# A titans-style attention kernel on Trainium2: TensorE's order within a head rearranged, and two score tiles put in one bank

## The chip, the cores and the metric

The kernel runs on one core of a Trainium2 chip. The metric is device time in microseconds of one execution; before the change it is 1196.02 us, the median of 3 runs (1195.2 to 1196.84). The core has TensorE (PE; its weight loads are shown apart as PEld), VectorE (DVE), ScalarE (ACT), GpSimd (POOL) and SyncE (SP), which issues most of the transfers. TensorE writes to PSUM, eight banks of 512 float32 columns on 128 partitions.

## The reference, cut to what matters

Two layers. The first (a gated recurrence and a binarized feed-forward network) isn't touched. The second has an attention part with a memory of two matrices per head, 8 batches x 8 heads, chunks of 64 rows, and a feed-forward part that sends each row to one of 8 experts:

```
keys, values = split(ss @ w_kv)                   # per head, 512 x 128
loss(ws, k, lr, v) = sum(mean((silu(k @ w0) @ w1 - v) ** 2) * lr)   # per chunk
surprise = -grad(loss)                            # for w0 and w1, each chunk
momentum = scan(mom_gate, surprise); updates = scan(1 - decay, momentum)
x    = q @ (mem_w0 + updates[0])                  # per chunk
vals = silu(x) @ (mem_w1 + updates[1])            # then rmsnorm, gate, @ w_combine
```

The kernel doesn't form the updates. It uses that the update of a chunk is a weighted sum of outer products of earlier rows: `x` is a projection of the input plus du^T times the weighted scores (inputs against queries), and `vals` is w1 times xs plus err^T times the weighted scores (s against xs), where s = silu(keys @ w0), xs = silu(x), err is the prediction minus the values and du the gradient behind the silu.

## The kernel before, in words

`attend` holds this second part. Its heads run as a pipeline: every engine has a hand-written function `step(f, s, z)`, which does the first half of head f (s, err, du, x of xs), the second half of head s = f - 1 (scores of xs, vals, output) and the end of head z = f - 2 (normalising and adding its output to acc). The texts number a pass by f: head 12 is the pass with f = (batch 1, head 4). In batches 2 to 6 each pass also does one block of 128 rows of the expert network (x is that block). `heads` unrolls batches 0 to 2 and 7 and runs batches 3 to 6 in a loop of eight passes per turn, whose last pass is f = (next batch, head 0). Nothing is planned: the order on each engine is the order of the code, and the engines meet in semaphores only. An engine that waits holds all that is behind it.

TensorE's order in a pass (L855 to L945): the projections for s into bank U, for the values into EB, for the queries into QA; the scores of xs (four tiles, `scores`, L836); in block passes the transposition of the block's rows into XB; w1 times s into EB (the prediction; EB then holds err); w1 times xs into VB and the product of the weighted scores with err_t (`apply`, L847); in block passes the expert's first product; the transpositions of err into XB; the product with err into U (for du); the scores of the queries, with the last tile behind the transpositions of du; the projection of x and its apply with du_t into XB; the expert's second product into U; vals times w_out into VB; the sums of squares into QA.

A product of two float32 values is made in one of two ways: `product` takes each operand as two float32r parts (high and low) and does three fast products; a plain float32 `matmul` does the rest. Tiles 0 and 1 of the scores (names yk, s_2) use the first, tiles 2 and 3 (yb, s_sb) the second, as do both applies, the transpositions, w_out and the experts. Tile i of the scores holds 450 - 128 i columns. The four tiles lie in banks 4, 5, 6 and, tile 3, behind tile 1 in bank 5; the order everywhere is `SC_ORDER`, 0, 1, 3, 2, with a signal after tiles 0, 3 and 2. VectorE's `weigh` (L1097) multiplies them with the coefficients cf into p_sb, which serves both halves in turn.

The low parts are made apart: xs_low and err_low on VectorE (L1126, L1171), s_low and qa_low on GpSimd (L1261), the high parts on ScalarE. Before acc can be added (L1138, from VB), GpSimd computes rs, a power (L1270), from VectorE's ms and then rg (L1274). VectorE's order in a pass: ms, xs_low, acc, the block's ids and xf (L1147), weigh for xs, in a batch's first head the copies yk, yb and cf, q_sb twice (L1167, L1169), err_low, du (L1174), weigh for the queries, the expert's output (L1182). ScalarE's: xs and its high part, s and its high part, the tanh, qa and its high part, err and its high part, vals, its square and high part, err_t (L998), the expert's hidden layer (L1002), du_t, the middle part of the square.

Of the kernel before, what the change touches and what calls it, by code (L numbers as in the profile page):

```python
# [11 lines left out]
ALU = mybir.AluOpType  # L12
# [3 lines left out]
P = 128  # L16
# [14 lines left out]
RING = 4  # L31
# [9 lines left out]
SC_BANK = [4, 5, 6, 5]  # L41
SC_COL = [0, 0, 0, 384]
P_COL = [0, 512, 1024, 896]
SC_ORDER = [0, 1, 3, 2]
# [657 lines left out]
def attend(nc, m, a, out):  # L702

    with ExitStack() as ctx:
# [117 lines left out]
        with nc.Block() as block_:  # L822

            @block_.tensor
            def _(pe):
# [9 lines left out]

                def scores(left_2, right_2, left, right, done, tiles=SC_ORDER):  # L836

                    for i in tiles:
                        out = m.bank[SC_BANK[i]][:, SC_COL[i]:SC_COL[i] + QW - P * i]
                        if i < 2:  # L840
# [3 lines left out]
                        if i != 1:  # L844
                            last.then_inc(done, 1)

                def apply(out, rows, made, n):  # L847
                    for i in SC_ORDER:
                        if i != 3:
                            pe.wait_ge(made, SC_BANKS * n + {0: 1, 1: 2, 2: 3}[i])  # L850
# [4 lines left out]
                def step(f, s, z):  # L855
# [12 lines left out]
                    if s is not None:  # L868
# [12 lines left out]
                    if s is not None:  # L881
                        pe.wait_ge(v_acc, k)
                        pe.wait_ge(a_et, k + 1)
                        product(VB[:, 0:QW], [w[:] for w in w1], [part[:] for part in xs_2])
                        apply(VB, err_t, v_p1, k).then_inc(p_v, 1)
                    if x is not None:
                        pe.wait_ge(v_xf, x + 1)
                        pe.wait_ge(a_qa, n + 1)
                        for k4 in range(FB):
                            last = pe.matmul(QA[:, k4 * P:k4 * P + P], w1s[:, k4 * P:k4 * P + P], xf, start=True, stop=True)  # L890
                        last.then_inc(p_h, 1)
                    if f is not None:
# [4 lines left out]
                        last.then_inc(p_et, 1)  # L897
                        pe.wait_ge(v_el, n + 1)
# [6 lines left out]
                        scores(yk, qa_2, yb, qa, p_s0, SC_ORDER[:-1])  # L905
# [4 lines left out]
                        scores(yk, qa_2, yb, qa, p_s0, SC_ORDER[-1:])  # L910
# [559 lines left out]
```

## Time and profile before

| | us |
|---|---|
| median of 3 runs | 1196.02 |
| profiled execution | 1189.44 |
| its span | 1187.6 |
| TensorE busy | 1100.7 (93%) |
| TensorE's weight loads busy | 917.9 (77%) |
| VectorE busy | 720.1 (61%) |
| ScalarE busy | 679.8 (57%) |
| GpSimd busy | 561.9 (47%) |

Times are those of one profiled execution. Matmuls are pipelined: a row's duration is longer than the distance to the next one, so the texts measure TensorE by distances between starts. A weight load normally runs ahead of its matmul, beside the one before. A row of the waits view gives who waited for whom, the total, how often, and the longest.

### The profile page before, as it was taken

The numbers are of one execution on the slowest core, as the hardware profiler recorded it, in microseconds if no ns is written. First come the engines' busy times: TensorE is split into PE (matmuls) and PEld (weight loads), VectorE is DVE, ScalarE is ACT, GpSimd is POOL, SyncE is SP. The second block draws the span as 40 slices with busy tenths as digits, with TensorE's granted clock in tenths as the row PEclk, the third lists the DMA queues.
The fourth block names the chain that finished last, engine by engine and source line by source line (L and its number), as shares of the span: only waits on it lengthen the run. The fifth ranks groups of instructions, "written<-read, shape, count | busy, mean of one in ns | idle before, by whom it ended". The sixth has DMA issues, their size and how long they took to land. (4 is left out here: it accounts for less than half of the span.)

```text
span 1187.6 us, 20255 instructions
## 1 busy us (share of the span) xinstructions
PE 1100.7 (93%) x6649; PEld 917.9 (77%) x6650; DVE 720.1 (61%) x1892; ACT 679.8 (57%) x1369; POOL 561.9 (47%) x571
## 2 busy tenths in 40 slices
PE   4589869999999999999999899998999899999995
PEld 3356547788888888888888788887888788888884
DVE  4488856877655655655555455554555555556785
ACT  4666635566565565655555455554556455556663
POOL 3167753487764434444433343343434343344553
PEclk9888959999999999999999899999999999999998
DMA  9133330000300000000000000000000000002222
GB/s 209 38 89 90 89 115 1 1 21 21 98 24 1 2 16 10 10 10 18 9 10 7 20 8 10 8 9 19 8 8 9 19 8 10 3 5 77 88 88 72
DMA packets 57537, 40.32 MB, mean 34 GB/s; under 512 B 4595, under 2 KB 52061, under 8 KB 57310
## 3 DMA queue, kind: packets, MB, share of 16 engines
q1 hardware_dynamic: 53894, 32.10, 9.9%
q0 software_dynamic: 2304, 4.74, 1.2%
q10 hardware_dynamic: 1248, 2.23, 0.6%
q8 instruction: 61, 1.00, 0.3%
q14 instruction: 30, 0.25, 0.1%
HBM read 21.71 MB, written 15.50 MB: 31 GB/s over the span
## 5 line engine op out<-in xcount | busy, mean ns | idle before, releaser
L1105 DVE TENSOR_TENSOR p_sb<-bank,cf 128x512 f32<-128x512 f32 (+3 forms) x512 | 218.9, 483 | 1.1 <-PE bank L828 1.0
L1286 POOL TENSOR_TENSOR sq_rest<-sq,sq_high 128x450 f32<-128x450 f32 x64 | 67.2, 1050 | 247.1 <-ACT sq_high L995 247.1
L851 PE MATMUL bank<-p_sb,du_t 128*128 128x450 f32 (+3 forms) x512 | 131.1, 399 | 0.0
L851 PE MATMUL bank<-p_sb,err_t 128*128 128x450 f32 (+3 forms) x512 | 130.1, 397 | 0.0
L851 PEld LDWEIGHTS bank<-p_sb,err_t 128*128 128x128 f32 x512 | 85.0, 190 | 40.0 <-DVE p_sb L1105 16.9
L851 PEld LDWEIGHTS bank<-p_sb,du_t 128*128 128x128 f32 x512 | 82.0, 190 | 43.8 <-issue 29.8
L1138 DVE SCALAR_TENSOR_TENSOR acc<-bank,rg,acc 128x128 f32<-128x128 f32 x224 | 62.9, 344 | 84.6 <-POOL rg L1274 84.6
L1290 POOL TENSOR_TENSOR sq_low<-sq_rest,sq_mid 128x450 bf16<-128x450 f32 x64 | 66.6, 1041 | 100.1 <-ACT sq_mid L1012 99.9
L973 ACT ACTIVATE s_sb<-bank 128x512 f32<-128x512 f32 x64 | 38.3, 599 | 108.0 <-PE bank L828 108.0
L967 ACT ACTIVATE xs<-bank 128x450 f32<-128x450 f32 x64 | 35.1, 548 | 109.7 <-PE bank L851 108.5
L1174 DVE SCALAR_TENSOR_TENSOR du<-q_sb,bank 128x512 f32<-128x512 f32 x64 | 44.0, 688 | 87.5 <-PE bank L828 87.5
L1301 POOL DMA_INDIRECT ffn_rows<-xl_all,ids x40 | 45.3, 1132 | 106.6 <-DVE xl_all L1182 106.6
L1261 POOL TENSOR_TENSOR s_low<-s_sb,s_high 128x512 fp32r<-128x512 f32 x64 | 82.5, 1289 | 26.0 <-ACT s_high L975 25.6
L1270 POOL TENSOR_TENSOR rs<-ms,neg_half 128x4 f32<-128x4 f32 x64 | 74.4, 1163 | 34.4 <-DVE ms L1120 33.2
L1182 DVE TENSOR_TENSOR xl_all<-bank,xl_all 128x128 f32<-128x128 f32 x40 | 11.7, 292 | 119.4 <-PE bank L918 119.4
L991 ACT COPY vals<-bank 128x450 f32<-128x450 f32 x64 | 34.3, 536 | 84.7 <-PE bank L851 84.7
L1261 POOL TENSOR_TENSOR qa_low<-qa,qa_high 128x450 fp32r<-128x450 f32 x64 | 74.0, 1157 | 9.3 <-ACT qa_high L982 8.1
L985 ACT COPY err<-bank 128x512 f32<-128x512 f32 x64 | 37.6, 587 | 68.5 <-PE bank L828 68.5
L937 PE MATMUL bank<-w_out,vals 128*128 128x128 f32 (+1 forms) x512 | 67.6, 275 | 1.9 <-DVE ew L1065 1.0
L473 POOL TENSOR_TENSOR r<-ve,neg_half 128x4 f32<-128x4 f32 (+1 forms) x24 | 35.4, 1473 | 69.9 <-DVE ve L642 44.9
L937 PEld LDWEIGHTS bank<-w_out,vals 128*128 128x128 f32 (+1 forms) x512 | 59.9, 179 | 2.7 <-DVE ew L1065 1.4
L1009 ACT COPY du_t<-bank 128x512 f32<-128x512 f32 x64 | 37.6, 587 | 34.8 <-PE bank L908 34.6
(304 smaller groups left out, 3193.0 us busy)
## 6 DMA issues: line engine op xcount, KB each, us to landing
x<-in_L_attn_inputs SPq DMA_DIRECT2D x16, 256.0 KB, 3.1
rows<-sorted_rows SPq DMA_DIRECT2D x40, 64.5 KB, 1.8
sorted_rows<-xl_all SPq DMA_DIRECT2D x1, 2064.0 KB, 14.7
x_rows<-x SPq DMA_DIRECT2D x8, 256.0 KB, 2.4
xn_rows<-xn SPq DMA_DIRECT2D x8, 256.0 KB, 2.4
xl_all<-xl SPq DMA_DIRECT2D x8, 256.0 KB, 3.4
ew<-in_L_ffn_w SPq DMA_DIRECT2D x8, 256.0 KB, 4.2
attn_out<-acc SPq DMA_DIRECT2D x7, 256.0 KB, 2.0
```

The source lines that it names most:

```text
L851: last = pe.matmul(out[:, P * i:QW], rows[:, i, :], p_sb[:, P_COL[i]:P_COL[i] + QW - P * i], start=False, stop=True, skip_group_check=True)
L937: pe.matmul(VB[0:r, t * P:t * P + P], vals[:, t * P:t * P + r], m.w_out[:, s[1], :], start=True, stop=True)
L973: nc.scalar.activation(s_sb[h % 2][:], U[:], ACT.Silu).then_inc(a_s, 1)
L985: nc.scalar.copy(err[:], EB[:]).then_inc(a_err, 1)
L1105: last = nc.vector.tensor_tensor(dst, src, w, ALU.mult)
L1138: last = nc.vector.scalar_tensor_tensor(sums, o, g, sums, ALU.mult, ALU.add)
L1174: nc.vector.scalar_tensor_tensor(du[:], q_sb[:], 0.5, U[:], ALU.mult, ALU.mult).then_inc(v_du, 1)
L1261: nc.gpsimd.tensor_tensor(parts[1][:], whole[:], parts[0][:], ALU.subtract).then_inc(done, 1)
L1270: nc.gpsimd.tensor_tensor(rs[:], ms[:], m.neg_half[:, 0:T], ALU.pow).then_inc(g_rs, 1)
L1286: nc.gpsimd.tensor_tensor(sq_rest[:], sq[:], sq_3[0][:], ALU.subtract).then_inc(g_rest, 1)
L1290: nc.gpsimd.tensor_tensor(sq_3[2][:], sq_rest[:], sq_3[1][:], ALU.subtract).then_inc(g_lo, 1)
L1301: nc.gpsimd.indirect_dma_start(m.ffn_rows, bass.IndirectOffsetOnAxis(ids[r][:, 0:1], axis=0), y[r], None).then_inc(s_y[r], 16)
```

## The change

1. The tiles: tile 3 lies in bank 6 behind tile 2, and the order is 0, 1, 2, 3, in two halves, NEAR (0, 1; three float32r products each) and FAR (2, 3; float32). Signals come after tiles 0, 1 and 3.
2. TensorE: after the near scores of xs comes w1 times xs, then w1 times s (the prediction), then the far scores. The block's rows are transposed into QA instead of XB. The transpositions of err come before the apply of vals and the expert's first product. All scores of the queries stand before the transpositions of du. The expert's second product and w_out move ahead of the projection of x and its apply, behind which only the sums of squares are left.
3. ScalarE: err_t ahead of the square of vals. (The last batch's gate rows move ahead of a branch that isn't taken there.)
4. VectorE: weigh in two parts, with the first q_sb and the copies yk between them; xf after the second q_sb.

```diff
-SC_BANK = [4, 5, 6, 5]
-SC_COL = [0, 0, 0, 384]
-P_COL = [0, 512, 1024, 896]
-SC_ORDER = [0, 1, 3, 2]
+SC_BANK = [4, 5, 6, 6]
+SC_COL = [0, 0, 0, 256]
+P_COL = [0, 512, 896, 1152]
+NEAR, FAR = (0, 1), (2, 3)
...
# scores, apply, weigh
-                        if i != 1:
+                        if i != 2:
                             last.then_inc(done, 1)
...
-                        if i != 3:
-                            pe.wait_ge(made, SC_BANKS * n + {0: 1, 1: 2, 2: 3}[i])
+                        pe.wait_ge(made, SC_BANKS * n + min(i + 1, SC_BANKS))
...
# TensorE
-                        scores(s_2[s[1] % 2], xs_2, s_sb[s[1] % 2][:, 2 * P:], xs, p_s1)
-                    if x is not None:
-                        r = s[1] % RING
-                        pe.wait_ge(m.s_rows[r], 16 * (turn(s) + 1))
-                        pe.wait_ge(a_xs, k + 1)
-                        pe.transpose(XB[:, 0:P], m.rows[r][:, 0:D], m.ident[:]).then_inc(p_t, 1)
+                        scores(s_2[s[1] % 2], xs_2, s_sb[s[1] % 2][:, 2 * P:], xs, p_s1, NEAR)
+                        pe.wait_ge(v_acc, k)
+                        product(VB[:, 0:QW], [w[:] for w in w1], [part[:] for part in xs_2])
                     if f is not None:
                         pe.wait_ge(g_sl, n + 1)
                         product(EB[:], [w[:] for w in w1], [part[:] for part in s_2[h % 2]], start=False).then_inc(p_e, 1)
                     if s is not None:
-                        pe.wait_ge(v_acc, k)
-                        pe.wait_ge(a_et, k + 1)
-                        product(VB[:, 0:QW], [w[:] for w in w1], [part[:] for part in xs_2])
-                        apply(VB, err_t, v_p1, k).then_inc(p_v, 1)
+                        scores(s_2[s[1] % 2], xs_2, s_sb[s[1] % 2][:, 2 * P:], xs, p_s1, FAR)
                     if x is not None:
-                        pe.wait_ge(v_xf, x + 1)
+                        r = s[1] % RING
+                        pe.wait_ge(m.s_rows[r], 16 * (turn(s) + 1))
                         pe.wait_ge(a_qa, n + 1)
-                        (the four products of w1s with xf, p_h)
+                        pe.transpose(QA[:, 0:P], m.rows[r][:, 0:D], m.ident[:]).then_inc(p_t, 1)
                     if f is not None:
                         pe.wait_ge(a_err, n + 1)
                         pe.wait_ge(a_xs, n)
                         for t in range(T):
                             last = pe.transpose(XB[:, t * P:t * P + P], err[:, t * P:t * P + P], m.ident[:])
                         last.then_inc(p_et, 1)
+                    if s is not None:
+                        pe.wait_ge(a_et, k + 1)
+                        apply(VB, err_t, v_p1, k, NEAR + FAR).then_inc(p_v, 1)
+                    if x is not None:
+                        pe.wait_ge(v_xf, x + 1)
+                        (the four products of w1s with xf, p_h)
...
-                        scores(yk, qa_2, yb, qa, p_s0, SC_ORDER[:-1])
+                        scores(yk, qa_2, yb, qa, p_s0, NEAR + FAR)
                         (v_du, the transpositions of du, p_dt)
-                        scores(yk, qa_2, yb, qa, p_s0, SC_ORDER[-1:])
-                        pe.wait_ge(a_et, n + 1)
-                        project(XB, m.w_x, f, SHIFT)
-                        pe.wait_ge(a_dt, n + 1)
-                        apply(XB, du_t, v_p0, n).then_inc(p_x, 1)
                     (the expert's second product, p_y; then vals times w_out)
+                    if f is not None:
+                        pe.wait_ge(a_et, n + 1)
+                        project(XB, m.w_x, f, SHIFT)
+                        pe.wait_ge(a_dt, n + 1)
+                        apply(XB, du_t, v_p0, n, NEAR + FAR).then_inc(p_x, 1)
...
# ScalarE, after vals (the same two lines leave the place behind sq_high)
+                    if f is not None:
+                        act.wait_ge(p_et, n + 1)
+                        nc.scalar.copy(err_t[:].rearrange("p t d -> p (t d)"), XB[:]).then_inc(a_et, 1)
...
# VectorE
-                        dve.wait_ge(v_w, x + 1)
-                        dve.wait_ge(p_t, x + 1)
-                        nc.vector.tensor_scalar(xf, XB[:, 0:P], ...).then_inc(v_xf, 1)
                     if s is not None:
                         dve.wait_ge(p_x, k + 1)
-                        weigh(s[1], p_s1, v_p1, k)
+                        weigh(s[1], p_s1, v_p1, k, NEAR)
                     (first head of a batch: yk, yb; then the first q_sb)
+                    if s is not None:
+                        weigh(s[1], p_s1, v_p1, k, FAR)
                     (first head of a batch: cf; then the second q_sb)
+                    if x is not None:
+                        dve.wait_ge(v_w, x + 1)
+                        dve.wait_ge(p_t, x + 1)
+                        nc.vector.tensor_scalar(xf, QA[:, 0:P], ...).then_inc(v_xf, 1)
                     (err_low, du)
-                        weigh(h, p_s0, v_p0, n)
+                        weigh(h, p_s0, v_p0, n, NEAR)
+                        weigh(h, p_s0, v_p0, n, FAR)
```

## Rows read from the trace of the kernel before

**Rows 1.** The page: busy us of each engine, share of the span, instructions.
```profile
PE 1100.7 (93%) x6649; PEld 917.9 (77%) x6650; DVE 720.1 (61%) x1892; ACT 679.8 (57%) x1369; POOL 561.9 (47%) x571
```
**Rows 2.** Stretches: length, busy us per engine, granted clock, DMA. Heads 12, 20, 29, 32, 33.
```profile
344.90:358.61 13.71, 13.71 (x91) 11.68 (x88) 7.72 (x19) 8.27 (x16) 6.09 (x6) 1.00 0.09 25
461.22:476.94 15.72, 15.72 (x107) 13.54 (x105) 8.91 (x24) 9.32 (x19) 6.80 (x7) 1.00 0.04 10
604.65:620.61 15.96, 15.96 (x104) 13.67 (x103) 8.93 (x24) 9.32 (x19) 6.90 (x8) 1.00 0.03 9
652.76:673.49 20.73, 16.17 (x102) 13.62 (x103) 11.72 (x36) 9.31 (x19) 9.19 (x10) 0.96 0.04 12
673.49:691.77 18.28, 18.28 (x102) 15.52 (x103) 6.79 (x15) 9.42 (x19) 4.52 (x5) 0.85 0.06 19
```
**Rows 3.** Waits, 600 to 647.8 us: waiter, releaser, total, times, longest.
```profile
PEld bank L851 <- DVE p_sb L1105: 1.2, 4, 0.4
...
PEld bank L828 <- POOL s_low L1261: 0.6, 3, 0.2
```
**Rows 4.** Timeline of head 29: start, length, engine, line; idle before in brackets.
```profile
605.85 1.05 POOL L1270 TENSOR_TENSOR rs<-ms,neg_half 128x4 f32<-128x4 f32 x1
...
606.74 0.37 PE L828 MATMUL bank<-xs_high,s_high 128*128 128x450 f32 x1
...
608.37 0.27 PE L877 MATMUL bank<-ident,rows 128*128 128x128 f32 x1
...
608.57 0.19 PEld L828 LDWEIGHTS bank<-s_high,w1n_high 128*128 128x128 f32 x1 [0.22 <-POOL s_low L1261]
608.57 0.50 PE L828 MATMUL bank<-s_high,w1n_high 128*128 128x512 f32 x1
...
608.91 0.39 PE L828 MATMUL bank<-s_low,w1n_high 128*128 128x512 f32 x1
...
612.04 0.54 ACT L991 COPY vals<-bank 128x450 f32<-128x450 f32 x1 [1.23 <-PE bank L851]
```
**Rows 5.** Timeline of head 12, from 344.90.
```profile
344.46 0.57 ACT L969 CAST xs_high<-xs 128x450 fp32r<-128x450 f32 x1
...
345.22 0.61 DVE L1126 TENSOR_TENSOR xs_low<-xs,xs_high 128x450 fp32r<-128x450 f32 x1
345.39 1.35 POOL L1270 TENSOR_TENSOR rs<-ms,neg_half 128x4 f32<-128x4 f32 x1 [0.82 <-DVE ms L1120]
...
345.88 0.60 ACT L973 ACTIVATE s_sb<-bank 128x512 f32<-128x512 f32 x1 [0.84 <-PE bank L828]
...
346.98 0.37 PE L828 MATMUL bank<-xs_high,s_high 128*128 128x450 f32 x1
...
347.06 1.12 DVE L1138 SCALAR_TENSOR_TENSOR acc<-bank,rg,acc 128x128 f32<-128x128 f32 x4 [1.22 <-POOL rg L1274]
...
348.05 0.71 PE L843 MATMUL bank<-xs,s_sb 128*128 128x66 f32 x4
...
348.55 0.50 PE L828 MATMUL bank<-s_high,w1n_high 128*128 128x512 f32 x1
...
348.88 0.39 PE L828 MATMUL bank<-s_low,w1n_high 128*128 128x512 f32 x1
...
349.96 2.01 PE L851 MATMUL bank<-p_sb,err_t 128*128 128x450 f32 x8
```
**Rows 6.** Timeline of head 0: third product of the prediction, transpositions of err.
```profile
177.38 0.40 PE L828 MATMUL bank<-s_high,w1n_low 128*128 128x512 f32 x1
...
178.45 0.66 PE L896 MATMUL bank<-ident,err 128*128 128x128 f32 x4 [0.68 <-ACT err L985]
```
**Rows 7.** Timeline of head 10: GpSimd and VectorE.
```profile
322.31 1.16 POOL L1261 TENSOR_TENSOR qa_low<-qa,qa_high 128x450 fp32r<-128x450 f32 x1
322.99 1.04 DVE L1169 SCALAR_TENSOR_TENSOR q_sb<-thu,q_sb 128x512 f32<-128x512 f32 x1
```
**Rows 8.** Timeline of head 32, first of a batch: the product with err.
```profile
661.76 0.50 PE L828 MATMUL bank<-err_high,w4t_high 128*128 128x512 f32 x1 [0.41 <-DVE err_low L1171]
```

More of the change, by code:

```diff
@@ L834, in project, with scores @@
                     return product(out[:, 0:width], [part[:, at[1], :] for part in w], y, stop=stop)
-                def scores(left_2, right_2, left, right, done, tiles=SC_ORDER):
+                def scores(left_2, right_2, left, right, done, tiles):
                     for i in tiles:
                         out = m.bank[SC_BANK[i]][:, SC_COL[i]:SC_COL[i] + QW - P * i]
-                        if i < 2:
+                        if i in NEAR:
                             last = product(out, [part[:, i * P:i * P + P] for part in left_2], [part[:, P * i:] for part in right_2])
@@ L843, in scores, with apply @@
                             last = pe.matmul(out, left[:, (i - 2) * P:(i - 1) * P], right[:, P * i:], start=True, stop=True)
-                        if i != 1:
+                        if i != 2:
                             last.then_inc(done, 1)
-                def apply(out, rows, made, n):
-                    for i in SC_ORDER:
-                        if i != 3:
-                            pe.wait_ge(made, SC_BANKS * n + {0: 1, 1: 2, 2: 3}[i])
+                def apply(out, rows, made, n, tiles):
+                    for i in tiles:
+                        pe.wait_ge(made, SC_BANKS * n + min(i + 1, SC_BANKS))
                         last = pe.matmul(out[:, P * i:QW], rows[:, i, :], p_sb[:, P_COL[i]:P_COL[i] + QW - P * i],
@@ L897, in step @@
                         last.then_inc(p_et, 1)
+                    if s is not None:
[3 more added lines that the diff above has]
+                        pe.wait_ge(v_xf, x + 1)
+                        for k4 in range(FB):
+                            last = pe.matmul(QA[:, k4 * P:k4 * P + P], w1s[:, k4 * P:k4 * P + P], xf, start=True, stop=True)
+                        last.then_inc(p_h, 1)
+                    if f is not None:
                         pe.wait_ge(v_el, n + 1)
@@ L995, in step @@
                         nc.scalar.copy(sq_3[0][:], sq[:]).then_inc(a_hi, 1)
-                    if f is not None:
-                        act.wait_ge(p_et, n + 1)
-                        nc.scalar.copy(err_t[:].rearrange("p t d -> p (t d)"), XB[:]).then_inc(a_et, 1)
                     if x is not None:
@@ L1095, in shifted, with weigh @@
                     nc.vector.tensor_copy(alpha_q[:], QA[:, 0:NT]).then_inc(v_shifted, 1)
-                def weigh(h, made, done, n):
-                    for i in SC_ORDER:
+                def weigh(h, made, done, n, tiles):
+                    for i in tiles:
                         ch = NC - 2 * i
```

25 lines of the change are left out of this document (13 added, 12 removed).

## Prediction

> **What bounds the kernel now.** The page's busy line comes first: TensorE 93%, the next engine 61% [rows 1]. Then single heads, read as stretches from one product of w_u to the next [rows 2]. Head 12, without expert work, takes 13.71 us and TensorE is busy for 13.71; head 20 (expert work, unrolled) 15.72 of 15.72; head 29 (expert work, in the loop) 15.96 of 15.96. The reader is to see that TensorE's own order is the period: an edit counts by the TensorE waits that it removes or makes, and work only moved within the order counts nothing. A pass of the head pipeline carries s and f in 63 cases: 23 without expert work (16 in batches 0 and 1, 7 in the last), 40 with it (8 unrolled, 32 in the loop). The waits view of three loop heads says what TensorE's weight loads wait for [rows 3]: p_sb, 1.2 us in four waits, and s_low, 0.6 us in three. The apply with err_t that waits for p_sb is recorded at 2.01 us in head 29 and in head 12 alike [rows 5], so that wait costs nothing: it runs in the shadow of the matmul before. The s_low wait does cost.
>
> **What goes.** In head 29 the load for w1 x s idles 0.22 us; one transposition of 0.11 us lasts 0.20, and the first product 0.34 instead of the usual 0.23, because its weights weren't loaded ahead [rows 4]. Lost: 0.09 + 0.11 = 0.20 us. In the new order the near scores and the three products w1 x xs stand before it. It would be wanted 1.08 + 0.61 us after 606.74, about 3.8 us into the head; s_low is there at about 3.65 (3.9 in head 29, where GpSimd's indirect DMA delayed it; the expert's last product now comes before w_out and the projection, so that this DMA leaves the queue earlier). So -0.20 us in each of 32 loop heads. In head 12 the first product takes 0.33, but the four far scores before it are recorded at 0.50 instead of 0.55 [rows 5]: some 0.05 is lost there; I take the same for the 8 unrolled heads, whose 15.72 already lacks most of the wait [rows 2]. Fewer changes between the two kinds of product give nothing: a first product of 0.33 with its last float32 matmul recorded short adds up to the usual sum.
>
> **What comes: the wait for err.** Before, 4.3 us of product w1 x xs, apply and expert work stood between the prediction and the transpositions of err. Now only the far scores (0.55) do, and in block heads one transposition of x rows (0.11). Head 0 has the bare chain [rows 6]: from the start of the third product of the prediction (177.38) to the first transposition of err (178.45), over ScalarE's copy, 1.07 us. Against it stand the third product itself, 0.23, the 0.55, and in block heads the 0.11. Idle: 1.07 - 0.78 = 0.29 us in a plain head, 0.18 in a block head, and 0.06 for weights not loaded ahead (the four transpositions there last 0.66 instead of 0.60). So +0.35 and +0.24. ScalarE is free: its list up to the float32r copy of qa is over well before.
>
> **What comes: the wait for acc.** The product w1 x xs overwrites the bank from which VectorE adds the last head's output, and it is now wanted at 348.05 - 344.90 = 3.15 us into the head, not at 4.45. In head 12 acc starts at 2.16 and lasts 1.12, so it ends at 3.28 and TensorE sees it at 3.33 [rows 5]. But acc comes through GpSimd's power rs, 1.35 us in head 12 while VectorE's xs_low runs (0.32 to 0.93 of the head), and 1.05 in head 29, where nothing runs beside it [rows 4, 5]. xs_low itself moves: TensorE ends the apply of xs 0.89 (w_out) or 1.78 us (w_out and expert) later than now, which puts xs_high's end at 344.46 + 0.57 + 0.89 = 345.92, 1.02 into the head, and xs_low at 1.05 to 1.66. The near scores want it at 2.08 (346.98): slack 0.4. The silu of s starts at 0.98 on ScalarE, no later than now, since ScalarE starts an independent operation some 0.1 before the last has ended. GpSimd's power starts at 0.48 as in head 12. Three outcomes. (a) Neither hinders the other: rs 1.05, rg at 1.62, acc 1.86 to 2.98, TensorE ready at 3.03: no wait. (b) xs_low is held until rs ends: VectorE's q_sb lasts 1.04 instead of 0.69 when GpSimd's qa_low is under way, and ends 0.56 after it [rows 7]. Then xs_low ends at 1.54 + 0.5, the near scores have it at 2.09, and acc ends near 3.1: 0.1 to 0.2 lost. (c) rs is stretched as in head 12 or more, to 1.43: acc seen at 3.42, 0.27 idle and 0.1 for the weights. I take 0.08, between (a) and (b); the ends are 0 and 0.36.
>
> The Trainium skill, "SBUF — State Buffer", section "SBUF: two separate sides", says that a VectorE operation with two SBUF inputs and a GpSimd operation exclude each other, and that the one that starts first keeps the shared ports for its whole length. The q_sb row above agrees roughly (0.56 us after qa_low's end, not the full 0.69). Taken strictly it makes case (b) larger; that is the second rival below.
>
> **The rest costs nothing.** Block heads now want the expert's hidden layer right after the transpositions of du. From the end of apply, TensorE has (distances between starts in head 29's timeline, 0.11 for each matmul of 128 columns) expert 8 x 0.11 = 0.89, product 0.72, near 1.05, far 0.55, transpositions 0.44 = 3.65 us; ScalarE's list from vals to the last hidden block ran 3.29 in head 29 (from 612.04), with the same members in another order, 0.20 after the apply's end, and 0.05 to be seen: 3.54. Cover 0.1 only; if it is gone, 0.1 in 40 heads. w_out wants vals over a microsecond after they are made. xf moves behind VectorE's second q_sb: ready near 7.0 us, the expert wants it at 7.7. The weights of the far tiles start when the far scores end (5.3 to 5.6) and are wanted at 7.1. SP's row loads wait for p_t a microsecond longer, but rows are fetched four blocks ahead. Tile 3 in tile 2's bank only lets both far tiles end in one signal. The first head of each batch gains: there VectorE's copies of yk and cf delay err_low, and TensorE idles 0.41 us plus 0.11 in front of the product with it [rows 8]. In the new order block heads reach that product 0.3 us after err_low; 5 x 0.5 = 2.5 us gained. The plain ones gain nothing: they lack the expert work as cover.
>
> **The sum.** Loop heads: -0.20 + 0.24 + 0.08 = +0.12, x32 = +3.8. Unrolled: -0.05 + 0.24 + 0.08 = +0.27, x8 = +2.2. Plain: -0.05 + 0.35 + 0.08 = +0.38, x23 = +8.7. First heads of a batch -2.5. Together +12.2 us. The profiled execution took 1189.44 us (span 1187.6 and 1.8 around it), the median of the runs is 1196.02, 6.6 above; the difference is added to the median: 1208.2 us.
>
> **Rivals.** (1) The power is stretched, case (c): for it, all 1.32 to 1.35 of the plain heads; against it, there rs starts while xs_low is under way, and in the new order it starts first. 0.28 more in 63 heads, +17.6: 1226 us. Chance 0.12. (2) xs_low is held for rs's whole length and then needs its full 0.61: seen at 2.20 where the near scores want it at 2.08, 0.12 and 0.10 for weights, 0.22 in place of 0.08: +8.8, so 1217 us. Chance 0.18. (3) No change: acc never waits (-5), and the err wait is half its price because the first weight load is hidden and ScalarE's copy starts as soon as the last column is out (-0.1 x 63): 1197 us. Chance 0.12. (4) Faster: the turns of the loop. A turn costs (20.73 - 15.96) + (18.28 - 15.96) = 7.1 us: TensorE idles over 4 us, and in the next head its granted clock is 0.85 of full, so for part of it at the lower of its two levels [rows 2]. The loop runs four times, so there are three turns. If the new order, in which other engines are further ahead at the turn, takes 5 us of each away, 15 us go, and the sum is -3: 1193 us. It decides from 4 us per turn. Against it: the wait before the turn's first product is TensorE's own issue, and its list is as long as before. Chance 0.08. That the change doesn't act at all is no case: every order here is written out by hand. The forecast, 1208, has 0.50.
>
> **Range and chances.** A measurement of this kernel tells some 0.2% (2.4 us) from no change. Forecast's own spread 1202 to 1213 (acc wait 0 to 0.16). To hold 8 in 10 the range runs from 1198 to 1224. Slower: 0.50 + 0.12 + 0.18 + a little of (3) = 0.81. Same: 0.10, most of (3). Faster: 0.09, (4) and the edge of (3).
>
> **What would show it.** Right: in the changed trace, TensorE's loads for the transpositions of err wait for ScalarE's err in nearly every head, 0.3 to 0.45 us as loads see it; no wait for s_low is left; plain heads take 14.0 to 14.15 us, loop heads 16.0 to 16.15. The acc step is right if loads for w1 x xs idle under 0.1 us, rs lasts 1.05 and xs_low starts 1.05 into the head. Wrong: plain heads at or under 13.7 (the err wait is hidden), rs of 1.4 (rival 1), near scores waiting for xs_low (rival 2), a turn of the loop under 3 us (rival 4), or the expert's second product waiting for its hidden layer.

## The result and the profile after

The changed kernel takes 1207.55 us (median of 4 runs, 1206.82 to 1209.74) against 1195.61 for the kernel before on the same chip: a ratio of 1.011, 95% interval 1.0088 to 1.0132. It is slower by 11.9 us; the forecast was 1208.

The first row is the page's busy line, as in [rows 1]: busy us of each engine, share of the span, instructions.

```profile
PE 1104.2 (92%) x6649; PEld 924.4 (77%) x6650; DVE 723.0 (60%) x1892; ACT 671.2 (56%) x1369; POOL 559.0 (46%) x571
```

The next rows are stretches, columns as in [rows 2]: heads 12, 20, 29, then 32 and 33 (the first turn of the loop), then head 7 of batch 0 and head 60 of the last batch.

```profile
360.81:374.75 13.94, 13.76 (x90) 11.71 (x88) 7.84 (x19) 8.14 (x16) 6.22 (x7) 1.00 0.10 25
478.71:494.46 15.75, 15.69 (x108) 13.60 (x105) 9.35 (x23) 9.17 (x20) 6.87 (x7) 1.00 0.04 10
621.68:637.51 15.83, 15.77 (x108) 13.68 (x105) 9.19 (x23) 9.19 (x20) 6.87 (x7) 1.00 0.04 9
669.15:688.82 19.67, 16.10 (x108) 13.78 (x105) 12.44 (x34) 10.15 (x21) 8.32 (x9) 1.00 0.04 10
688.82:704.59 15.77, 15.71 (x103) 13.62 (x103) 7.43 (x17) 8.22 (x18) 5.63 (x5) 1.00 0.08 26
287.07:302.35 15.28, 14.10 (x90) 11.72 (x88) 9.40 (x21) 8.76 (x18) 11.10 (x12) 1.00 0.05 18
1123.99:1138.44 14.45, 14.04 (x90) 11.80 (x88) 9.44 (x24) 8.68 (x17) 7.03 (x8) 1.00 0.29 84
```

The same two heads, 7 and 60, in the kernel before:

```profile
274.62:288.36 13.74, 13.74 (x90) 11.69 (x88) 10.21 (x21) 8.88 (x18) 11.42 (x12) 1.00 0.06 20
1112.31:1126.01 13.70, 13.70 (x90) 11.69 (x88) 11.07 (x25) 8.80 (x17) 7.36 (x7) 1.00 0.30 88
```

Head 12 lost 0.23 us, head 29 gained 0.13, and heads 7 and 60, plain heads like 12, lost 1.54 and 0.75. I added the distances between the starts of successive heads, all 63 of them, in each profiled execution:

```
heads                       before   after   difference
0 to 8                      131.62  141.10   +9.5
9 to 15 (plain)              96.01   97.65   +1.6
16                           14.34   14.80   +0.5
17 to 24 (unrolled)         126.82  126.59   -0.2
25 to 56 (loop)             530.06  523.07   -7.0
57 to 62 (last batch)        82.43   87.26   +4.8
sum                         981.28  990.47   +9.2
```

Of the +9.5 in heads 0 to 8, heads 3, 6, 7 and 8 carry 5.2; head 4 (16.81 to 18.93) and head 0 (12.81 to 14.45) carry 3.8, which isn't shown to be this change's: head 4 takes 18.7 in experiments 1 and 5 too, and up to 21.5 in others, and head 0 varies between 12.6 and 14.5 over the experiments. With 2.9 us more behind the start of head 63, the last, which waits for acc too, this is the 12 us by which the medians differ. (The spans differ by 17.8 since the profiled execution of before reached head 0 at 172.1 us, those of all other kernels here at 174.6 to 178.6, with the same code until then.)

Waits of TensorE's weight loads over the whole span, after: waiter, releaser, total, times, longest.

```profile
PEld bank L888 <- ACT err L987: 18.6, 64, 1.1
...
PEld bank L828 <- DVE acc L1140: 11.5, 12, 1.3
...
PEld bank L896 <- DVE xl_all L1174: 3.0, 5, 0.6
...
PEld bank L828 <- DVE err_low L1177: 2.6, 3, 1.0
```

The same view of before. The rows for p_sb and s_low are those of [rows 3], now over all heads.

```profile
PEld bank L851 <- DVE p_sb L1105: 16.9, 57, 0.4
...
PEld bank L828 <- POOL s_low L1261: 8.0, 29, 1.0
PEld bank L828 <- DVE err_low L1171: 6.4, 8, 1.6
```

The wait for err is where it was forecast, in every head. The wait for acc isn't 63 small ones but 12, most of them about 1 us: 6.1 us in five of them up to head 8 (heads 3, 4, 6, 7 and 8), 4.4 us in five behind head 58 (59 to 63). A wait that the prediction didn't have stands at L896, the expert's first product: in the first head of each batch with expert work (24, 32, 40, 48, 56) it waits 0.5 to 0.6 us for xf (L1174; the view gives xf under the name xl_all). Head 12's timeline, answering to [rows 5]:

```profile
361.30 1.04 POOL L1277 TENSOR_TENSOR rs<-ms,neg_half 128x4 f32<-128x4 f32 x1
...
361.86 0.63 DVE L1128 TENSOR_TENSOR xs_low<-xs,xs_high 128x450 fp32r<-128x450 f32 x1 [0.66 <-ACT xs_high L971]
...
362.65 1.12 DVE L1140 SCALAR_TENSOR_TENSOR acc<-bank,rg,acc 128x128 f32<-128x128 f32 x4 [0.16 <-POOL rg L1281]
...
363.95 0.38 PE L828 MATMUL bank<-xs_high,w1n_high 128*128 128x450 f32 x1
...
366.10 0.33 PE L888 MATMUL bank<-ident,err 128*128 128x128 f32 x1 [0.18 <-ACT err L987]
```

Here the steps came out as written: xs_low 1.05 into the head, rs 1.04 long, acc over at 2.96, no wait before w1 x xs. The same places in head 60:

```profile
1121.71 1.16 POOL L1297 TENSOR_TENSOR sq_low<-sq_rest,sq_mid 128x450 bf16<-128x450 f32 x1 [0.68 <-ACT sq_mid L1015]
1122.83 1.26 POOL L1313 TENSOR_TENSOR ew<-ew 128x512 f32<-128x512 f32 x1
1125.03 1.01 POOL L1277 TENSOR_TENSOR rs<-ms,neg_half 128x4 f32<-128x4 f32 x1 [0.94 <-DVE ms L1122]
```
```profile
1124.13 0.69 DVE L1227 TENSOR_TENSOR ew<-ew 128x512 f32<-128x512 f32 x1 [2.16 <-POOL ew L1313]
1124.74 0.15 DVE L1121 TENSOR_SCALAR ms<-bank 128x3 f32<-128x3 f32 x1
...
1125.04 0.66 DVE L1128 TENSOR_TENSOR xs_low<-xs,xs_high 128x450 fp32r<-128x450 f32 x1
1126.35 1.12 DVE L1140 SCALAR_TENSOR_TENSOR acc<-bank,rg,acc 128x128 f32<-128x128 f32 x4 [0.65 <-POOL rg L1281]
```
```profile
1127.53 0.47 PE L828 MATMUL bank<-xs_high,w1n_high 128*128 128x450 f32 x1 [0.23 <-DVE acc L1140]
```

These are GpSimd, VectorE and TensorE. In the last batch GpSimd has a product for the finished rows (ew, L1313) behind its list for the squares, and VectorE adds its result (add_rows, L1227) ahead of ms. sq_low waits for ScalarE's sq_mid; from there everything follows: the product, add_rows, ms 0.75 into the head instead of 0.18, rs 0.55 later than in head 12, acc over at 3.48 where it is wanted at 3.15.

### The profile page after: what moved, and what is told of

Its sections match the earlier page's. It is cut to its first block and busy times, and to the rows that moved or that the text cites. A ratio compares the mean times of both kernels' runs of the same rounds, so it can differ in the third digit from the quotient of the medians.

```text
span 1205.4 us, 20211 instructions
## 1 busy us (share of the span) xinstructions
PE 1104.2 (92%) x6649; PEld 924.4 (77%) x6650; DVE 723.0 (60%) x1892; ACT 671.2 (56%) x1369; POOL 559.0 (46%) x571
## 3 DMA queue, kind: packets, MB, share of 16 engines
q0 software_dynamic: 2304, 4.74, 1.2%
## 5 line engine op out<-in xcount | busy, mean ns | idle before, releaser
L850 PE MATMUL bank<-p_sb,err_t 128*128 128x450 f32 (+3 forms) x512 | 125.8, 388 | 0.1
L850 PE MATMUL bank<-p_sb,du_t 128*128 128x450 f32 (+3 forms) x512 | 125.3, 387 | 0.1
L850 PEld LDWEIGHTS bank<-p_sb,du_t 128*128 128x128 f32 x512 | 93.6, 189 | 36.9 <-issue 24.1
L850 PEld LDWEIGHTS bank<-p_sb,err_t 128*128 128x128 f32 x512 | 88.9, 190 | 34.8 <-issue 24.0
L1277 POOL TENSOR_TENSOR rs<-ms,neg_half 128x4 f32<-128x4 f32 x64 | 70.3, 1099 | 81.1 <-DVE ms L1122 81.0
L1121 DVE TENSOR_SCALAR ms<-bank 128x3 f32<-128x3 f32 x64 | 10.2, 160 | 121.9 <-PE bank L943 121.9
L1128 DVE TENSOR_TENSOR xs_low<-xs,xs_high 128x450 fp32r<-128x450 f32 x64 | 41.1, 642 | 37.3 <-ACT xs_high L971 36.9
L843 PEld LDWEIGHTS bank<-xs,s_sb 128*128 128x128 f32 x256 | 45.3, 189 | 5.5
```

Of the source, the lines that this page charges most:

```text
L843: last = pe.matmul(out, left[:, (i - 2) * P:(i - 1) * P], right[:, P * i:], start=True, stop=True)
L850: last = pe.matmul(out[:, P * i:QW], rows[:, i, :], p_sb[:, P_COL[i]:P_COL[i] + QW - P * i], start=False, stop=True, skip_group_check=True)
L1128: nc.vector.tensor_tensor(xs_2[1][:], xs[:], xs_2[0][:], ALU.subtract).then_inc(v_xl, 1)
L1277: nc.gpsimd.tensor_tensor(rs[:], ms[:], m.neg_half[:, 0:T], ALU.pow).then_inc(g_rs, 1)
```

## The experiments

Theory A: the price is the wait for err (0.3 to 0.4 us in every head), and the changed order makes vals and the squares late, so that GpSimd's list runs over into the next head where the list is full (scatters in batch 0, the finished rows in the last). Theory B: w1 x xs so early is itself too expensive. Theory C: it is the chosen order of VectorE. All ratios are against the kernel before, with 95% intervals; "sum" is the sum of the heads in the profiled execution. The experiments ran on three chips, on which the kernel before takes 1195.1 (1 to 4), 1192.7 (5 to 8) and 1195.7 us (9 to 11), so across them compare ratios or sums, not times.

**1. The tail alone.** The kernel before with only this: expert's second product and w_out ahead of the projection and the apply of du_t.

```diff
-                        project(XB, m.w_x, f, SHIFT)
-                        apply(XB, du_t, v_p0, n).then_inc(p_x, 1)
...
+                        project(XB, m.w_x, f, SHIFT)
+                        apply(XB, du_t, v_p0, n).then_inc(p_x, 1)
                         pe.wait_ge(g_lo, k + 1)
```

> The kernel before, with one part of the change: the expert's second product and w_out stand ahead of the projection of x and its apply. Theory: the gain of the changed kernel's loop heads comes from here. The indirect DMA leaves GpSimd's queue earlier, the power rs starts 0.5 us into the head in place of 1.2, and s_low is there when it is wanted: loop heads 15.92 -> 15.6 to 15.7, unrolled expert heads 15.71 -> 15.6, plain heads stay at 13.71, the first and the last batch lose nothing because acc is still wanted late. About 1185 to 1188 us against some 1195.6 before. Rival: the loop heads' gain came from the halves (one change between float32r and float32 products fewer, the other order of the far tiles); then this part alone moves the loop heads by under 0.1 us each and the time by under 3 us.

1187.11 us, ratio 0.9947 (0.9918 to 0.9976); sum 970.91. Loop heads go from 15.95 to 15.70, plain heads stay (13.70): this part of the change gains 6 us by the ratio, 8 by the medians and 10 by the sums, and the loads' waits for s_low fall from 29 to 4.

**2. err's transpositions back.** The changed kernel with them behind the expert's first product, and err_t behind the square, as before.

```diff
                     if f is not None:
-                        pe.wait_ge(a_err, n + 1)
-                        (the transpositions of err)
                     if s is not None:
                         apply(VB, err_t, v_p1, k, NEAR + FAR).then_inc(p_v, 1)
...
+                        pe.wait_ge(a_err, n + 1)
+                        (the transpositions of err)
                         pe.wait_ge(v_el, n + 1)
```

> The changed kernel with the transpositions of err back behind the apply and the expert's first product (and ScalarE's err_t back behind the square). Theory: the wait for err is the main loss in ordinary heads. Plain ones 13.94 -> 13.55 (0.34 idle and 0.06 for the load), expert heads 15.82 -> 15.5; the waits for acc in the first and last batch stay. 23 x 0.39 + 40 x 0.3 = 21 us less than the changed kernel: 1187. Rival: the wait only moves, because ScalarE now makes err_t later and the expert's hidden layer or the projection of x waits for it: less than 8 us are won, over 1199.

1193.76 us, ratio 0.9982 (0.9961 to 1.0004); sum 974.37. Plain heads 13.55 and loop heads 15.53, as expected: the early err costs 0.39 and 0.30 there, and the sum falls by 16.1 us. The time misses the expected 1187 by 7: heads 24, 32, 40, 48 and 56 get 0.4 to 0.6 longer each, as p_sb and xf come late there (0.7 to 0.8 us of wait each), and the heads behind the turns, whose granted clock differs, take 1.5 us more. But heads 6 and 7 take 14.6 and heads 59 to 62 14.07 to 14.57: acc is still waited for. Ahead of head 60 sq_rest runs as early as before (4.74 us ahead, before 4.79), but sq_low starts 2.30 ahead instead of 2.68, since it waits for sq_mid. Late vals alone aren't the reason. Of the 9.6 us that heads 3, 6 to 8 and 59 to 62 had lost, 4.6 come back.

**3. w1 x xs back** behind the prediction in the changed kernel, the far scores ahead of it.

> The changed kernel with the far scores again ahead of the prediction and the product of w1 and xs behind it. Theory: acc is wanted 1.2 us later, so the waits for it in the first and last batch (heads 0 to 8 and 58 to 62 are 14 us longer than before together) go almost entirely, -10 us; the err wait changes little (1.07 against 0.23 + 0.61), 0.23 for 0.34 in plain heads, but one change of kind of product comes back, +0.11: ordinary heads stay within 0.1. About 1197. Rival: those heads are long for another reason, such as VectorE's and GpSimd's extra work itself; then the time stays at 1205 or over.

1199.23 us, ratio 1.0029 (1.0006 to 1.0051); sum 987.01. Loop heads 15.83 to 15.74 (the 0.08 wait for acc is gone), plain 13.94 still. The product no longer waits for acc, but in heads 3, 4, 6 to 8, 59, 60, 62 and 63 the prediction right there waits for s_low, which is behind the same rs in GpSimd's order (waits of the loads, whole span):

```profile
PEld bank L828 <- POOL s_low L1268: 6.1, 10, 1.0
```

So the heads 3, 6 to 8 and 59 to 62 get back 3.7 of their 9.6 us, not the 10 expected. (Heads 0 to 8 together, 140.39 for 141.10, hide it, since head 4 happens to take 1.0 more.) Theory B holds for that part only, 8 us by the medians and 3.5 by the sums for the whole run: the rest is late on GpSimd, whichever result TensorE asks for first.

**4. add_rows later** in the last batch, in the middle of the next head on VectorE.

```diff
-                        if c > 0:
+                        if c == H - 1:
                             add_rows(c - 1)
...
                         weigh(s[1], p_s1, v_p1, k, FAR)
+                        if last_head(s) is not None and last_head(s) > 1:
+                            add_rows(last_head(s) - 2)
```

> The changed kernel, but in the last batch VectorE's addition of finished rows (add_rows, 0.68 us) is made in the middle of the next head instead of at the end of its own, where it stands ahead of ms. Theory: it delays ms, rs, rg and acc, and acc holds w1 x xs: heads 59 to 62 go from 14.46 to 14.96 to 13.95, 4 us less, 1203.5. Rival: GpSimd's product of finished rows (1.26 us), which stays where it is, holds the same chain: under 1 us less.

1214.81 us, ratio 1.017 (1.0149 to 1.0191): a miss. Head 59 fell from 14.96 to 14.10, but heads 60 to 62 rose to 15.6 to 16.2. VectorE's row in head 61:

```profile
1139.18 1.14 DVE L1222 SCALAR_TENSOR_TENSOR ew<-ew,alpha_q 128x128 f32<-128x128 f32 x4 [3.57 <-DMA ew<-attn_out]
```

The transfer that this sum waits for is issued by SP only after add_rows; ms stands behind the sum. Moving a step moves its DMA too.

**5. The tail and the copies.** Experiment 1, and VectorE's copies yk, yb and cf of each batch's first head behind err_low.

> The kernel before with the tail of the change (as in e1_tail) and, in the first head of each batch, VectorE's copies yk, yb and cf behind err_low instead of ahead of the two q_sb. Theory: in those heads TensorE waits about 0.5 us for err_low; the copies are wanted only by the scores of the queries, and there is room for them while VectorE waits for the product with err. First heads 14.35 -> 13.8 and 16.39 -> 15.8, eight of them, 4 us less than e1_tail: 1183. Rival: the copies then hold du or the scores and the wait only moves; same time as e1_tail, 1187.

1181.13 us, ratio 0.99 (0.9875 to 0.9924); sum 966.95. Heads 16, 24 and 56 take 13.72, 15.70 and 15.70, against 14.35, 16.39 and 16.39 in experiment 1: 0.63 to 0.69 each in front of err_low.

**6. err back, the copies, and the middle square.** Experiment 2, the copies as in 5, and on ScalarE sq_mid ahead of du_t.

```diff
-                    if f is not None:
-                        act.wait_ge(p_dt, n + 1)
-                        nc.scalar.copy(du_t...).then_inc(a_dt, 1)
                     if s is not None:
                         act.wait_ge(g_rest, k + 1)
                         nc.scalar.copy(sq_3[1][:], sq_rest[:]).then_inc(a_mid, 1)
+                    if f is not None:
+                        act.wait_ge(p_dt, n + 1)
+                        nc.scalar.copy(du_t...).then_inc(a_dt, 1)
```

> e2_err_back with the copies yk, yb and cf behind err_low, and ScalarE's middle part of the square ahead of du_t. Theory: e2's ordinary heads (13.55 and 15.53) are the shortest of all, since they have one change from float32 to float32r products fewer and no err wait; what it loses is in the first heads of a batch (0.4 us against e1_tail) and in batches 0 and 7, where GpSimd's list runs over into the next head because its last part waits for the middle square, which stands behind du_t. Both mended: first heads 0.5 to 0.9 us shorter (5 us in all), heads 6, 7 and 58 to 62 some 0.4 each (3 us): 8 us under e2_err_back's 1193.8, so 1186. Rival: acc stays the bound in those heads, because rs waits for ms and not for GpSimd's list: under 4 us.

1171.85 us, ratio 0.9824 (0.9799 to 0.9849); sum 959.03, the best of all, 21 us under the kernel before on the same chip. It beats its expectation by 14 us, of which some 3 are the chip's. Of the 15.3 by which the sum falls from experiment 2, 9.7 lie in heads 16, 24 and 56 and in the turns, where copies stood (0.8 of it in the heads behind the turns, whose granted clock differs), and 4.6 in heads 6, 7 and 59 to 62, where no copy stands: these go from 14.07 to 14.60 down to 13.61 to 13.76. That is sq_mid's. Head 8, which has both, gave 2.0 more, and head 4 took 0.7.

**7. The square first.** The changed kernel with only err_t back behind the square.

> The changed kernel with one thing put back: ScalarE's err_t behind the square of vals and its high part. Theory: in batches 0 and 7 GpSimd has extra work (scatters, starts, products of finished rows) at the end of its list, the list waits for the high part of the square, which the change makes 1.0 us later (0.66 from vals, 0.35 from err_t ahead of it), and so rs, acc and w1 x xs come late. With 0.35 to 0.47 given back, heads 6, 7, 8 and 59 to 62 get 0.3 to 0.5 shorter each, 3 us in all: 1204. Ordinary heads unchanged. Rival: VectorE's own extra work ahead of ms sets rs; nothing changes.

1207.97 us, ratio 1.0123 (1.0102 to 1.0145); sum 993.91. The expected 1204 isn't reached. Heads 6, 7 and 8 get 0.29 shorter each, as expected, but heads 59 to 62 still take 14.46 to 14.95, and loop heads 0.07 more. Ahead of head 60 sq_rest runs 0.35 us earlier, sq_low doesn't: it waits for sq_mid.

**8. Far scores of the queries first**: one change more between float32r and float32 products in each head.

> The changed kernel with the far scores of the queries (float32) ahead of the near ones (float32r), with the signals and VectorE's weighing in that order too: one more change from float32 to float32r products per head, no work added, and nothing there waits. Theory: such a change costs TensorE 0.11 us, as the first product of a group is 0.10 to 0.11 longer: ordinary heads 13.94 -> 14.05 and 15.83 -> 15.94, 7 us more, 1214.5. Rival (the prediction's step): the longer first product is made up by a shorter record of the float32 matmul before it, and the time stays.

1205.77 us, ratio 1.0101 (1.0078 to 1.0123); 9 us under the expected 1214.5. The time doesn't tell it from the changed kernel's 1207.55; the sum, 992.54, is 2.1 above, as heads 59 to 62 happened to take 1.4 less together and head 0 1.6. The ordinary heads do tell: 14.07 for 13.94 in plain ones, 15.92 for 15.83 in the loop. TensorE and its weight loads where the near scores follow the far ones (two views, head 12):

```profile
367.32 0.66 PE L843 MATMUL bank<-qa,yb 128*128 128x194 f32 x4
367.79 0.45 PE L828 MATMUL bank<-qa_high,yk_high 128*128 128x450 f32 x1
368.07 0.37 PE L828 MATMUL bank<-qa_low,yk_high 128*128 128x450 f32 x1
368.28 0.37 PE L828 MATMUL bank<-qa_high,yk_low 128*128 128x450 f32 x1
```
```profile
367.76 0.19 PEld L828 LDWEIGHTS bank<-qa_high,yk_high 128*128 128x128 f32 x1
```

The load begins 0.03 ahead of its matmul, and the first step is 0.28 where the others are 0.21. In the changed kernel the prediction follows another product; its load begins 0.10 ahead (at 364.46) and its first step is 0.24:

```profile
364.56 0.40 PE L828 MATMUL bank<-s_high,w1n_high 128*128 128x512 f32 x1
...
364.80 0.39 PE L828 MATMUL bank<-s_low,w1n_high 128*128 128x512 f32 x1
```

By distances in head 12 the changed kernel takes 1.55 us for the scores of the queries and this one 1.61: the first near product gives 0.09 more, and the far scores ahead of it 0.03 less (0.47 for 0.50), so the rival is right in a third. Another 0.06 of the 0.13 lies in the apply with du_t, 1.85 for 1.79: its tiles changed their order with the scores, which the expectation left out.

**9. Both squares first**: experiment 7 and sq_mid ahead of du_t. It tells whether the list hangs on sq_mid in both batches.

> The changed kernel with both of ScalarE's rounding steps for the squares put first: square and high part ahead of err_t (as in the run that moved only these), and the middle part ahead of du_t. Nothing moves on TensorE. Theory: the waits for acc in the first and the last batch come from GpSimd's list, and its last link differs between the two. In the last batch the low part of the squares (sq_low) waits for the middle part, which stands behind du_t (2.37 us before the next head, against 2.76 in the kernel before); with it ahead, sq_low starts at about -2.6 us instead of -2.28, the product for the finished rows ends at about -0.35, add_rows and ms follow 0.4 us sooner, acc starts at about 2.0 us and heads 59 to 62 take 13.95 to 14.0 us instead of 14.95. In batch 0 sq_low waits not for ScalarE but for the two scatter issues and for sq_rest, which stays 0.4 us later than in the kernel before (vals come 0.66 us later by TensorE's order): heads 6 to 8 keep 14.9 to 15 us. Price: du_t copied 0.7 us later (from about -2.7 to -2.1 us before the head's end), just where TensorE wants it: 0 to 0.1 us on each of 56 heads. Sum: -4 (last batch) + 0 to +5: about 1205 us (1201 to 1209). Rival, that these waits come from VectorE's own order (the changed order of weigh and q) and GpSimd's list follows it: heads 59 to 62 stay at 14.5 to 15 us.

1204.87 us, ratio 1.0098 (1.0066 to 1.0129); sum 989.47. Head 60, GpSimd:

```profile
1121.32 1.04 POOL L1296 TENSOR_TENSOR sq_low<-sq_rest,sq_mid 128x450 bf16<-128x450 f32 x1 [0.68 <-ACT sq_mid L1011]
1122.32 1.32 POOL L1312 TENSOR_TENSOR ew<-ew 128x512 f32<-128x512 f32 x1
1124.60 1.01 POOL L1276 TENSOR_TENSOR rs<-ms,neg_half 128x4 f32<-128x4 f32 x1 [0.96 <-DVE ms L1121]
```

The head starts at 1124.01: sq_low at -2.69, rs at 0.59, and heads 59 to 62 take 14.08, against 14.03 for the plain heads without finished rows. The mechanism in the last batch is shown, and theory C falls: VectorE's order wasn't touched. The price is 0.09 us in plain heads and 0.07 in the loop. Heads 6 and 7 take 14.53, less than the 14.9 expected. GpSimd in head 7, which starts at 286.59:

```profile
285.61 1.19 POOL L1259 DMA_INDIRECT sorted_rows<-xl_all,place  x1 [0.17 <-issue]
286.83 0.81 POOL L1263 TENSOR_TENSOR ew<-lr_th,starts 128x256 f32<-128x256 f32 x1
287.60 1.04 POOL L1276 TENSOR_TENSOR rs<-ms,neg_half 128x4 f32<-128x4 f32 x1
```

Here rs stands behind the scatter and the product of the starts, 1.01 into the head, and so starts 0.05 ahead of xs_low and isn't stretched, where the expectation had it stretched. The rest of the lateness is that of vals: it is nearly gone in experiment 6 (13.68 and 13.76) and back in 11 (14.53), which differ in err's place alone.

**10. The best version with w1 x xs back** behind the prediction.

> The best version so far (err's transpositions where the kernel before has them, the copies of yk, yb and cf behind err_low, the middle part of the squares ahead of du_t), and now also the product of w1 and xs back behind the prediction, the far scores ahead of the prediction. Theory: in loop heads the product then no longer waits for acc (0.08 us, as the same edit gave 0.09 in the changed kernel), in plain heads nothing changes: 15.53 to 15.45 us in 32 heads, 13.56 stays: 1171.85 - 2.5 = 1169 us (1165 to 1173). Rival, that the saving in the changed kernel was by its late row transposition only, which is waiting for nothing here: no change, 1172.

1176.03 us, ratio 0.9835 (0.9794 to 0.9876); sum 960.35. The gain isn't there. The ratio can't be told from that of 6; the heads can: plain ones take 13.61 for 13.54 to 13.63, unrolled ones 15.58 for 15.48, and those of the loop 15.57 on average in both. The wait for acc goes, but the prediction now follows the far scores and takes 0.80 us instead of 0.69. Head 12:

```profile
356.87 0.50 PE L843 MATMUL bank<-xs,s_sb 128*128 128x194 f32 x3
357.22 0.50 PE L828 MATMUL bank<-s_high,w1n_high 128*128 128x512 f32 x1
357.56 0.40 PE L828 MATMUL bank<-s_low,w1n_high 128*128 128x512 f32 x1
```

The first step is 0.34, 0.10 more than in the changed kernel.

**11. The best version with err early** as in the changed kernel.

> The best version with one thing of the change put back: err's transpositions ahead of the application of the rows and of expert 1, as the changed kernel has them. No head of it should wait for acc in the last batch, so the price of this move stands alone. Theory: +0.38 us in a plain head (0.34 idle for err, then 0.06 for the exposed load, less 0.02), +0.30 in heads with a block, + up to 0.1 where du_t now comes late, and waits for acc in heads 6 and 7: 31 x 0.4 + 32 x 0.3 + 2.5 = +24 us: about 1196 us (1190 to 1199). Rival, that the loss of the changed kernel lies mostly in its GpSimd list and copies, and err's place costs little: under 1182 us.

1200.95 us, ratio 1.0052 (1.003 to 1.0073); sum 988.35. Against 6 that is 27 us by the ratios and 29.3 by the sums (6.8 of them in head 4 and the turns, which vary), for one move: 0.47 in a plain head (13.57 to 14.04), 0.35 in a loop head (15.54 to 15.90), with du_t now late for its apply (waits of the loads below), and heads 6 to 8 wait 0.5 us each for acc again.

```profile
PEld bank L850 <- ACT du_t L1014: 4.3, 22, 0.4
```

The expectation was 5 us short, 3 by the ratios; theory A's first part holds.

## Why the prediction came out

The time was right to half a microsecond, and that closeness is luck: errors of 7 and 11 us cancel in it. Term by term:

- **What bounds the kernel**: right. TensorE's order was the period wherever it was the period before. What the views of single heads didn't say is how near another bound was in the heads that weren't looked at.
- **The wait for err**: right in mechanism and place. Idle 0.34 us in a plain head and 0.23 in a block head, where 0.29 and 0.18 had been taken from head 0's bare chain, and 0.06 for the load (0.33 for the first matmul instead of 0.27), as forecast. It is the largest price of the change: 16 us in the sum by experiment 2, 29 by experiment 11. (The working says that 4.3 us of TensorE's work stood between the prediction and these transpositions. By distances it is 3.35 in head 29 and 2.46 in head 12; the 4.3 entered no term.)
- **Fewer changes of kind give nothing**: wrong. The first step of a float32r product behind float32 matmuls is 0.07 to 0.11 us too long (before, 8 and 10), and the float32 matmuls ahead of it make up for 0.03 of that in 8 and for nothing in head 12 of before, where the far scores take their usual 0.50. Between experiments 1 and 2 plain heads fall from 13.70 to 13.55 by order alone: 0.10 in the prediction product and 0.06 in the apply with du_t (1.85 to 1.79). So plain heads lost 0.38 - 0.08 (acc, not waited for) + 0.04 (err) - 0.10 (0.15 gained by the order, 0.05 forecast) = 0.24; measured 0.23.
- **The loop heads**: wrong in sign, -0.10 to -0.13 in most of them instead of +0.12: 15.83 us, where 16.0 to 16.15 was to show that the working was right. From experiments 1 and 2: the tail -0.25 (with the 0.20 forecast for s_low in it), the other order -0.17, though acc's 0.08 is in that, err +0.30 instead of +0.24. The missed term is the order without err. In head 29 the two experiments reach the apply with err_t within 0.02 us of each other; it then takes 1.95 us in 1 and 1.80 in 2, and the apply with du_t 1.85 and 1.79, with 0.06 given back in the expert's first product. The loads wait for p_sb 81 times in 1 and 7 times in 2, a wait that the prediction had put at nothing. How much is p_sb's and how much the tiles' new order isn't shown apart (the same 0.06 came with the order in 8). These edits had been searched for losses only.
- **The wait for acc**: in ordinary heads between the cases (a) and (b), as taken: 0.08 in a loop head, none in heads 9 to 15. Rivals 1 and 2 did not come there: rs lasted 1.04, xs_low 0.63, and the near scores waited for neither. Rival 1's stretch of rs did come in single heads: 1.44 to 1.49 in heads 6 to 8, 59 and 61 to 63.
- **The step that failed**: "Plain: +0.38, x23". All 23 were taken as head 12. In heads 3, 6, 7, 8 and 59 to 62 GpSimd's list is fuller (scatters, the product of the starts, the finished rows), and acc ended later before, too: at 3.55 in head 7 and 3.37 in head 60, hidden since it was wanted at 4.45. Asked for at 3.15 it costs even without any delay, and the new order delays it by 0.1 to 0.8 more. These eight heads lost 9.6 us; forecast were 3.0. (Heads 4 and 63 wait for acc too, 1.15 and 0.99.)
- **First heads of a batch**: -2.5 forecast. Heads 24, 32, 40, 48 and 56 changed by -0.56, -1.06, -0.25, -0.16 and +0.02: -2.0. In size near it, but not by its mechanism. The wait for err_low (0.65) did go there, but xf, which now stands on VectorE behind the copies as well, is made at 8.0 to 8.3 us into these heads where the expert wants it at 7.6, so that 0.5 to 0.6 come back as the wait at L896. The step "xf: ready near 7.0, wanted at 7.7" left out the copies in these heads (it holds in others: 6.8 in head 29). Half of the -2.0 is head 32, where the turn's idle time fell from 4.6 to 3.6. 5 and 6 show what is to be had.
- **Rival 4, the turns**: a turn's two heads together took 39.0, 37.8 and 37.7 us before and 35.4, 37.4 and 37.4 after. Time did go there, 3.6 us in the first, under the 4 from which the rival was to decide; the order is not shown to be the cause (last section).

So the 12.2 is right as a sum of wrong parts: 7 us too little for the fuller lists, and the heads with expert work and the turns 11 us better than forecast; the rest is the tail and heads 0 and 4 (2.9 and 3.8, of which 0.8 were in the forecast), less 2 in the other plain heads (0.23 where 0.38 was forecast). The sign did not hang on these: the wait for err alone carries it.

## What to carry to other kernels

Where one engine's order is the period, a move is priced head by head: look up when the wanted result ends in the head with the fullest list on the other engines, not in the typical one. A result that an engine copies out should be asked for as late as the order allows (moving err's transpositions forward, by 1.5 us in a plain head and 2.5 in a block head, cost 29 us), and a step that another engine waits for (sq_mid) belongs ahead of one that has slack (du_t), even at equal total work. And a copy that only some heads make (yk, yb and cf here) belongs in the pricing of those heads, for everything that stands behind it. In this kernel each place where a split product follows plain float32 matmuls costs 0.06 to 0.1 us.

## What the runs showed of the hardware

**Who starts first.** Experiment 7, head 60, GpSimd and VectorE:

```profile
1126.78 1.50 POOL L1276 TENSOR_TENSOR rs<-ms,neg_half 128x4 f32<-128x4 f32 x1 [0.94 <-DVE ms L1121]
```
```profile
1126.78 0.63 DVE L1127 TENSOR_TENSOR xs_low<-xs,xs_high 128x450 fp32r<-128x450 f32 x1
```

Here both start at the same hundredth and rs takes 1.50. In the changed kernel's head 60 rs starts at 1125.03, 0.01 ahead of xs_low, and takes 1.01; in head 7 of experiment 9 it starts 0.05 ahead and takes 1.04. A hundredth of a microsecond decides over 0.5: head 60 takes 14.46 in the one and 14.95 in the other. The Trainium skill, "SBUF — State Buffer", section "SBUF: two separate sides", says that the operation that starts first keeps the shared ports for its whole length. The rows agree only in part: when both start together, rs grows by 0.49, less than the whole 0.63; when rs is first, xs_low isn't held at all (0.66 in that head 60, 0.63 in head 12, where rs had been under way for 0.56 us). Behind a larger operation of GpSimd it is: head 7 of the changed kernel, two views.

```profile
287.74 0.81 POOL L1264 TENSOR_TENSOR ew<-lr_th,starts 128x256 f32<-128x256 f32 x1
288.50 1.45 POOL L1277 TENSOR_TENSOR rs<-ms,neg_half 128x4 f32<-128x4 f32 x1
```
```profile
288.13 0.92 DVE L1128 TENSOR_TENSOR xs_low<-xs,xs_high 128x450 fp32r<-128x450 f32 x1 [0.66 <-ACT xs_high L971]
```

Here xs_low, started under the product of the starts, takes 0.92, and then rs, started under xs_low, 1.45.

**The turn of the loop.** TensorE is idle for 3.6 to 4.0 us in a turn of the changed kernel (19.67 - 16.10 in head 32), and the granted clock of the next head differs from turn to turn. Stretches of the changed kernel, heads 41 and 49; head 33 stands above with 1.00.

```profile
819.68:837.01 17.33, 17.27 (x103) 14.91 (x103) 7.26 (x15) 8.33 (x18) 5.62 (x5) 0.90 0.07 24
952.21:969.53 17.32, 17.26 (x103) 14.93 (x103) 7.26 (x15) 8.32 (x18) 5.62 (x5) 0.90 0.07 24
```

A head at 1.00 takes 15.8 us, at 0.90 17.3, and at 0.85, in the kernel before, 18.3 [rows 2]. Most kernels show a mixture over their three turns (experiment 2: 16.96, 18.00, 16.92), the same code in the same place; in 4, 6 and 7 all three are at 0.90. Up to 2.5 us per turn lie in it: of the 3.6 us by which the changed kernel's first turn is shorter, head 33 has 2.5, at 1.00 instead of 0.85. What decides it in a given turn stays open.
